# The routed feed-forward part at the end of a token mixer, done chunk by chunk, with one ranking operation per part

### What is the reference?

```python
def _L1_ffn_ref(x, attention_mask, wr, br, w1, b1, w2, b2):
    ...
    weights = (jnp.einsum('bsd,do->bso', x, wr) + br)[..., 0]
    k = max(1, int(CAPACITY * s))
    kk = k - 1 if k > 1 else 1
    _, idx = jax.lax.top_k(weights, k)
    sel_idx = idx[:, :kk]
    sel = jnp.take_along_axis(x, sel_idx[:, :, None], axis=1)
    h = jax.nn.gelu(jnp.einsum('bkd,dh->bkh', sel, w1) + b1)
    y = jnp.einsum('bkh,hd->bkd', h, w2) + b2
    w_sel = jnp.take_along_axis(weights, sel_idx, axis=1)
    y = y * w_sel[..., None]
    ...
    processed = jnp.zeros_like(x).at[batch_idx, sel_idx].set(y)
    return processed + x
```

### What was edited?

Statistics: ScalarE forms the sum and the squared deviation of each tile, three tiles after every second recurrent step; the last three tiles are done after the last step. The deviation's root and the reciprocal are taken for 21 tiles during the last step and for three after it, and ScalarE writes the normed tiles. The turned tokens are copied twice, to partitions 0 to 63 and 64 to 127, and f32 matmuls on two halves of the rows take the place of the split ones. The routing weight of a token is turned from a row to a column by TensorE instead of being picked out by the identity. One ranking operation (`(column - own) > earlier`, where `earlier` holds a tiny negative number for earlier tokens and zero else) takes the place of two. All six chunks are unrolled, and each goes through routing, ranking, feed-forward and bias by itself. The results are finished in two pieces of 12 tiles, behind all ranks, and stored in two pieces. In the last recurrent step VectorE adds the two memories of each product before TensorE sums it (one matmul in place of two), and the sums of the oldest rows come after the third chunk instead of last. The bias-free routing weight is ranked; the biased one scales.

```diff
--- before.py
+++ after.py
...
+        X4_BANKS, FY_BANK = (0, 2), 4
+        WCOL_BANKS = (1, 2)
+        FUP_BANKS = ((5, 6), (3, 7))
+        FINAL = ((0, 12), (12, 24))
+        LEAST = -2.0 ** -126
         SCALE = float(D // HEADS) ** -0.5
...
             out_t = out.rearrange("b s d -> (b s) d").rearrange("(t p) d -> p t d", p=P)
-            for c in range(3):
+            for c, (t0, t1) in enumerate(FINAL):
                 sp.wait_ge(out_ready, c + 1)
-                sp.dma_start(out_t[:, 8 * c:8 * c + 8, :], h[:, 8 * c:8 * c + 8, :]).then_inc(stored, 16)
-            sp.wait_ge(stored, 3 * 16)
+                sp.dma_start(out_t[:, t0:t1, :], h[:, t0:t1, :]).then_inc(stored, 16)
+            sp.wait_ge(stored, len(FINAL) * 16)
...
+            def add_x4(c):
+                pool.wait_ge(norm4_ready, 4 * c + 4)
+                t = tiles4(c)
+                pool.tensor_tensor(h[:, t, :], h[:, t, :], x4_tok[:, t, :], ALU.add).then_inc(x4_added, 1)
+            def add_bias(c):
+                pool.wait_ge(fy_taken, c + 1)
+                t = tiles4(c)
+                pool.tensor_tensor(fy[:, t, :], fy[:, t, :], fb2_sb[:, :].unsqueeze(1).to_broadcast([P, 4, D]), ALU.add)\
+                    .then_inc(fy_biased, 1)
+            for c in range(CHUNKS - 1):
+                add_x4(c)
+            add_bias(0)
+            add_x4(CHUNKS - 1)
+            for c in range(1, CHUNKS):
+                add_bias(c)
...
+            def tile_statistics(q):
+                act.wait_ge(mixo_used, 4 * q + 4)
+                wait(act, tile_squares, 3 * q)
+                for i in range(3):
+                    t = 3 * q + i
+                    act.activation(tile_scratch[:, i, :], h[:, t, :], ACT.Copy, scale=-1.0 / D, accum_out=sum1[:, t:t + 1])\
+                       .then_inc(tile_sums, 1)
+                for i in range(3):
+                    t = 3 * q + i
+                    act.wait_ge(tile_sums, t + 1)
+                    act.activation(tile_scratch[:, i, :], h[:, t, :], ACT.Square, bias=sum1[:, t:t + 1], accum_out=var1[:, t:t + 1])\
+                       .then_inc(tile_squares, 1)
+            def deviations(first, last):
+                act.wait_ge(tile_squares, last)
+                act.wait_ge(eps_set, 1)
+                act.activation(var1[:, first:last], var1[:, first:last], ACT.Sqrt, scale=1.0 / D, bias=eps_sb[:, 0:1]).then_inc(std4_ready, 1)
+            def norm4(first, last):
+                for t in range(first, last):
+                    act.activation(x4_tok[:, t, :], h[:, t, :], ACT.Identity, scale=rstd1[:, t:t + 1], bias=half1[:, t:t + 1])\
+                       .then_inc(norm4_ready, 1)
...
+                if t == IMAGES - 1:
+                    deviations(0, KNOWN)
                 if t:
                     act.wait_ge(u_sum, t)
                     act.activation(UU[:, t, :].rearrange("p (b r) -> p b r", b=2), ps[:, U_BANK:U_BANK + 2, 0:HALF_ROW],
                                    ACT.Copy).then_inc(u_evac, 1)
                 if t:
...
-
-            std(1)
...
+            def take_x4(c):
+                act.wait_ge(x4_turned, c + 1)
+                for half in range(2):
+                    act.activation(x4_cols[D * half:D * half + D, 512 * c + 256:512 * c + 512], ps[0:D, X4_BANKS[1], 256:512], ACT.Copy)                       .then_inc(x4_taken_a, 1)
+            def take_wcols(c):
+                act.wait_ge(wcol_ready, c + 1)
+                for half in range(2):
+                    c0 = 512 * c + 256 * half
+                    act.activation(wcols[:, c0:c0 + 256], ps[:, WCOL_BANKS[half], 0:256], ACT.Copy).then_inc(wcol_taken, 1)
+            def take_fy(c):
+                act.wait_ge(fdown_ready, c + 1)
+                act.activation(fy[:, tiles4(c), :], ps[:, FY_BANK, 0:4 * D], ACT.Copy).then_inc(fy_taken, 1)
+            take_x4(0)
+            tile_statistics(IMAGES // 2 - 1)
+            deviations(KNOWN, TILES)
+            take_wcols(0)
+            for c in range(CHUNKS):
+                for a in range(2):
+                    act.wait_ge(fup_ready, 2 * c + a + 1)
+                    wait(act, fdown_ready, c - 1)
+                    act.activation(fhid[c % 2][:, a, :], ps[:, FUP_BANKS[c % 2][a], :], ACT.Gelu_apprx_tanh, bias=fb1T[:, a:a + 1])\
+                       .then_inc(fgelu_done, 1)
+                if c == 0:
+                    act.wait_ge(rstd4_ready, 2)
+                    norm4(KNOWN, TILES)
+                if c + 1 < CHUNKS:
+                    take_x4(c + 1)
+                if c:
+                    take_fy(c - 1)
+                if c + 1 < CHUNKS:
+                    take_wcols(c + 1)
+            take_fy(CHUNKS - 1)
...
+                joined = t == IMAGES - 1
                 for c in range(reading_chunks(t)):
+                    if joined and c == 3:
+                        sum_old(t, False)
                     m = sums_before(t, True) + c
                     pe.wait_ge(prod_ready, m + 1)
                     n = min(2, t + 1 - 2 * (c + old))
                     for i in range(n):
                         row = SUM_ROWS[m % 3][:, i, :].rearrange("p (c r) -> p c r", c=2)
-                        for memory in range(2):
+                        for memory in range(1 if joined else 2):
                             last = mm(ps[:, HS_BANK, 0:HALF_ROW], ident[:, :], row[:, memory, :],
                                       start=(c == 0 and i == 0 and memory == 0),
-                                      stop=(not old and 2 * c + i == t and memory == 1))
+                                      stop=((joined or (not old and memory == 1)) and 2 * (c + old) + i == t))
                     last.then_inc(summed, 1)
-                if old:
-                    pe.wait_ge(old_read, olds_before(t + 1))
-                    for i in range(2 * old):
-                        row = FOUR_ROWS[:, 4 - 2 * old + i, :].rearrange("p (c r) -> p c r", c=2)
-                        for memory in range(2):
-                            last = mm(ps[:, HS_BANK, 0:HALF_ROW], ident[:, :], row[:, memory, :], start=False,
-                                      stop=(i == 2 * old - 1 and memory == 1))
-                    last.then_inc(old_summed, 1)
+                if old and not joined:
+                    sum_old(t, True)
+            def sum_old(t, closes):
+                old = old_read_chunks(t)
+                pe.wait_ge(old_read, olds_before(t + 1))
+                for i in range(2 * old):
+                    row = FOUR_ROWS[:, 4 - 2 * old + i, :].rearrange("p (c r) -> p c r", c=2)
+                    for memory in range(2):
+                        last = mm(ps[:, HS_BANK, 0:HALF_ROW], ident[:, :], row[:, memory, :], start=False,
+                                  stop=(closes and i == 2 * old - 1 and memory == 1))
+                last.then_inc(old_summed, 1)
             def turn_state(t):
...
+            def turn_x4(c):
+                pe.wait_ge(norm4_ready, 4 * c + 4)
+                wait(pe, x4_taken_v, 2 * c)
+                wait(pe, x4_taken_a, 2 * c)
+                for i in range(4):
+                    last = tr(ps[0:D, X4_BANKS[i // 2], P * i:P * i + P], x4_tok[:, 4 * c + i, :])
+                last.then_inc(x4_turned, 1)
...
+            def weight_columns(c):
+                pe.wait_ge(x4_taken_v, 2 * c + 2)
+                pe.wait_ge(x4_taken_a, 2 * c + 2)
+                wait(pe, wcol_taken, 2 * c)
+                wait(pe, wtok_taken, c)
+                for half in range(2):
+                    rows_, c0 = slice(D * half, D * half + D), 512 * c + 256 * half
+                    last = mm(ps[:, WCOL_BANKS[half], 0:256], fraw[rows_, FWR:FWR + P], x4_cols[rows_, c0:c0 + 256])
+                last.then_inc(wcol_ready, 1)
+            def token_weights(c):
+                pe.wait_ge(wcol_taken, 2 * c + 2)
+                for i in range(4):
+                    t0 = P * (4 * c + i)
+                    last = tr(ps[:, WCOL_BANKS[0], 256 + i:257 + i], wcols[0:1, t0:t0 + P])
+                last.then_inc(wtok_turned, 1)
+            def fup(c):
+                wait(pe, fgelu_done, 2 * c - 2)
                 for a in range(2):
-                    mm_split(ps[:, 2 * e + a, :], fsplit[:, FW1 + P * a:FW1 + P * a + P], xTH3[:, bass.ds(ch * 512, 512)],
...
+            def fdown(c):
+                pe.wait_ge(fgelu_done, 2 * c + 2)
+                wait(pe, fy_taken, c)
+                for i in range(4):
                     for a in range(2):
-                        last = mm(ps[:, 4 + e, D * s:D * s + D], fhid[e][:, a, P * s:P * s + P], w2_sb[:, a, :],
+                        last = mm(ps[:, FY_BANK, D * i:D * i + D], fhid[c % 2][:, a, P * i:P * i + P], w2_sb[:, a, :],
                                   start=(a == 0), stop=(a == 1))
                 last.then_inc(fdown_ready, 1)
...
+            pe.wait_ge(ld_ffn, 16)
+            pe.wait_ge(wr_set, 1)
+            weight_columns(0)
```

(166 more changed lines are left out.)

12 lines of the change are left out of this document (2 added, 10 removed).

### What does the profiler show before the change?

How to read it: one execution, slowest core, us unless ns; L and a number is a source line. 1 busy time by engine, 2 the same in 40 slices (tenths; PEclk the granted TensorE clock), 3 DMA queues, 4 the chain that set the end, 5 groups by cost and what they waited for, 6 DMA issues and landing times.

```text
span 972.7 us, 11043 instructions
## 1 busy us (share of the span) xinstructions
PE 815.8 (84%) x3732; PEld 498.6 (51%) x3732; DVE 764.2 (79%) x1157; ACT 276.0 (28%) x874; POOL 568.0 (58%) x419
## 2 busy tenths in 40 slices
PE   4989999989997788889999888989788887869393
PEld 4977777764442344445544444545444444435373
DVE  2446877764653797789999899999999999892887
ACT  0136766644444432322212113020202000000231
POOL 2000222222445768989998999989897997540101
PEclk9988999989996688978988989899899898989655
DMA  9500000000000000000000000000000000000001
GB/s 156 78 2 1 2 1 1 1 1 1 1 1 0 1 0 0 1 1 0 1 0 1 1 0 1 0 1 1 1 0 1 0 1 0 1 0 0 1 0 32
DMA packets 17654, 7.07 MB, mean 7 GB/s; under 512 B 10076, under 2 KB 17446, under 8 KB 17606
## 3 DMA queue, kind: packets, MB, share of 16 engines
q1 hardware_dynamic: 10950, 3.95, 2.5%
q10 hardware_dynamic: 6400, 2.41, 1.6%
q0 software_dynamic: 256, 0.08, 0.2%
HBM read 5.64 MB, written 0.79 MB: 7 GB/s over the span
## 4 chain that ended last, share of the span: by engine, by line
DVE 29%; PE 11%; POOL 11%; issue 9%; ACT 2%; DVEq 1%; POOLq 0%; ACTq 0%
PE ps L813 10%; POOL prod L521 6%; DVE prod L1649 5%; DVE ps L1652 5%; DVE ps L1655 5%; DVE prod L1639 4%; POOL xn L548 4%; DVE ps L1618 2%; DVE over L1758 1%; DVE tie L1752 1%; DVE ksum L1608 1%; PE ps L817 1%; DVE QE L1662 1%; DVE top L1661 1%; ACT hs L769 0%
## 5 line engine op out<-in xcount | busy, mean ns | idle before, releaser
L813 PE MATMUL ps<-prod,ident 128*128 128x384 f32 x752 | 287.3, 536 | 74.0 <-DVE prod L1639 73.8
L813 PEld LDWEIGHTS ps<-prod,ident 128*128 128x128 f32 x752 | 152.7, 209 | 205.8 <-issue 81.8
L521 POOL TENSOR_TENSOR prod<-keys 128x2304 f32<-128x2304 f32 (+2 forms) x45 | 203.3, 4532 | 1.2
L1639 DVE TENSOR_TENSOR prod<-values,ps 128x1536 f32<-128x1536 f32 (+1 forms) x102 | 164.2, 1620 | 15.1 <-ACT values L787 5.2
L529 POOL TENSOR_TENSOR prod<-keys,QE 128x1536 f32<-128x1536 f32 (+3 forms) x40 | 117.8, 2957 | 9.8 <-DVE ps L1652 9.7
L1618 DVE TENSOR_REDUCE ps<-prod 128x72 f32<-128x2304 f32 (+2 forms) x45 | 102.8, 2289 | 9.0 <-POOL prod L521 8.8
L813 PE MATMUL ps<-xn,ident 128*128 128x384 f32 x272 | 103.9, 535 | 1.7 <-POOL xn L548 1.7
L655 ACT ACTIVATE probs<-ps,negmax 128x192 f32<-128x192 f32 x192 | 78.1, 419 | 47.1 <-DVE negmax L1391 46.8
L813 PE MATMUL ps<-slowT,xT 64*128 64x486 f32 (+3 forms) x224 | 77.6, 604 | 15.1 <-ACT beta L740 15.1
L813 PEld LDWEIGHTS ps<-xn,ident 128*128 128x128 f32 x272 | 56.3, 210 | 51.6 <-issue 20.2
L777 ACT ACTIVATE ps<-QE 128x384 f32<-128x384 f32 x15 | 7.4, 494 | 255.6 <-DVE QE L1662 255.6
(11 more groups left out here) (225 smaller groups left out, 1323.4 us busy)
## 6 DMA issues: line engine op xcount, KB each, us to landing
pixels<-in_x_dram ACTq DMA_DIRECT2D x24, 64.0 KB, 8.2
pixels<-in_x_dram SPq DMA_DIRECT2D x24, 64.0 KB, 7.9
out_dram<-h SPq DMA_DIRECT2D x3, 256.0 KB, 2.6
W_raw<-in_L_ffn_W_dram SPq DMA_DIRECT2D x2, 256.0 KB, 8.7
h<-in_txt_dram ACTq DMA_DIRECT2D x2, 128.0 KB, 7.8
h<-in_txt_dram ACTq DMA_DIRECT2D x1, 256.0 KB, 11.8
W_sb<-in_L_ffn_W_dram SPq DMA_DIRECT2D x1, 256.0 KB, 11.3
tokW_raw<-in_L_tok_W_dram SPq DMA_DIRECT2D x1, 192.0 KB, 3.2
```

What stands on the lines that cost most here:

```text
L521: pool.tensor_tensor(GRAM_ROWS[m % 2][:, 0:n, :], KK[:, 3 * c:3 * c + n, :], by_unit(KK[:, t, :], n), ALU.mult).then_inc(gram_prod, 1)
L813: return pe.matmul(o, lhsT, rhs, start=start, stop=stop)
L1639: dve.tensor_tensor(by_width(SUM_ROWS[m % 3][:, 0:n, :]), by_width(UU[:, first:first + n, :]), over_width(weights[:, first:first + n, :]), ...
```

### How long did it take before?

| | us |
|---|---|
| median of 3 executions (lowest to highest) | 973.61 (970.16 to 974.27) |
| the profiled execution's own time | 974.73 |
| its span | 972.7 |
| busy: PE, DVE, ACT, POOL | 815.8, 764.2, 276.0, 568.0 |

### Faster or slower?

Run time went down by 3.3%.

The changed kernel takes 940.33 us (939.44 to 941.91), against 972.73 us before (the three executions above and one more): 32.4 us less, a ratio of 0.9671, 95% interval 0.9645 to 0.9698. The profiled execution's span is 939.0 us, before 972.7.

The account below looks back on a forecast made before the run. TensorE's sums bound the last step and TensorE paces the last part: start about 895.5 us, six chunks plus ends, finishing and store, ending about 957 us (slow clock) or 935 (fast). Slow weighed more: 23 us less, 951 us, range 937 to 962.

Parts of the forecast that it names:

- VectorE's serial front goes: Last part: norm, turn, split, routing and picking for all tiles on VectorE before any rank disappear; no separate size given.
- Half of the ranking goes: Last part: half of VectorE's ranking, which ended last before, disappears; no separate size given.
- TensorE then sets the pace: Last part, six chunks: TensorE paces them, about 8.6 us a chunk at 1.2 GHz, about 5 us at 2.4 GHz.
- the slow level: TensorE at 1.2 GHz in the last part: end at about 957 us, weighed more than 2.4 GHz, near 935 us.
- the forecast start of the last part: After the last recurrent step: the last part starts at about 895.5 us, against 900.15 us before.
- a sign that the down projection keeps the clock low: Feed-forward: small matmuls behind weight loads kept the clock at 0.50 though TensorE was busy 8.66 of 10 us.
- The half-row matmuls overlap: Chunks: two pairs, 1.13 us for 512 columns, half for 256, overlap at full clock; otherwise, at half clock, 978 us.
- The last state comes 5 us sooner: Last recurrent step: joined products halve 24 TensorE matmuls, VectorE pays about 2.75 us six times; state some 5 us earlier.

### Why was the prediction right, and which term was mis-sized?

The prediction forecast a faster kernel, 951 us in a range of 937 to 962; it is 940.33 us. The main cause of the gain of 32.4 us is that the first rank no longer waits for a norm, split, routing and picking of all tiles on VectorE: it comes 5.7 us behind the last rows instead of 30.6. With the statistics and the norm of all tiles moved back behind the last rows, and ranking, chunks and matmuls as changed, the first rank came after 31.5 us again and the kernel took 960.4 us, 20.1 us more. What the new split, routing and picking are worth alone wasn't tried.

- *VectorE's serial front goes.* Right, and the largest part: in the kernel before, VectorE was busy for 27.86 of the 30.61 us between the last rows and the first rank.
- *Half of the ranking goes.* Right as a condition, not as a cause. In the kernel before, one operation instead of two gave a ratio of 0.997 (0.9937 to 1.0003): VectorE waited 15.08 us for the bias and the feed-forward instead. In the changed kernel, two operations cost 9.9 us, and ranking behind all chunks cost 10.6 us. The parts don't add up to 32.4 us; each is worth what it is with the others in place.
- *TensorE then sets the pace, at 8.6 us a chunk at 1.2 GHz or 5 us at 2.4 GHz, and the slow level weighs more.* The mechanism was right; this weight is the mis-sized term. From the forecast start of the last part, 895.5 us, to its end at 957 or 935 us are 61.5 us at the slow level and 39.5 at the fast one; the last part took 40.6. The clock was at 1.00 from 910 to 925 us, and a chunk took 4.1 to 4.5 us; only the first two pairs of matmuls ran at half clock (2.93 instead of 1.56 us). In the run with one input of a small VectorE product (128x21) taken from PSUM, in which the clock stayed at 0.50 longer, a chunk took 7.7 us. So the chunk was priced about 0.9 us too high at either level as well. The prediction had taken the 0.50 of the old feed-forward, where TensorE was busy for 8.66 of 10 us, as a sign that the down projection keeps the clock low; the same operation took 1.90 us at full clock here. What in the old order kept the clock low while TensorE was that busy stays open.
- *The half-row matmuls overlap.* Right: 1.56 us for two of 512 and two of 256 columns at full clock.
- *The last state comes 5 us sooner.* Wrong: 25.2 us from the coefficients' scaling to the state, before and after. Joining the two memories of each product on VectorE, with the oldest sums moved in front, was worth 5.5 us (the kernel without both took 945.81 us), but the product of 128x21 elements in front of the weighing took 5.01 us, because GpSimd's long product (128x3072, 5.36 us) had begun 0.4 us earlier. The sum had no term for that product, nor for GpSimd's: with the statistics behind the last rows, and so without the small product here, the first joining addition was held up instead (4.33 us), and the last state came 2.4 us sooner, not 5.

The Trainium skill says the same of that product: in "SBUF — State Buffer", section "SBUF: two separate sides", a VectorE operation with two SBUF inputs and a GpSimd operation that reads SBUF lock each other out for a whole instruction. The traces agree: 5.01 us with both inputs in SBUF, 0.18 us with one in PSUM beside the same product of GpSimd.

That the time lies in the range is in part luck, since the two errors have opposite signs: with a last state 5 us sooner, as forecast, and the last part as measured, the time would have been about 935 us, an estimate from 940.33, and below the range.

### What carries over to other kernels?

When a tail waits for one long serial front, moving the front beside earlier work can be worth more than a faster tail: here it was worth 20 us for the statistics, while halved ranking alone ended in a wait for another chain. Before an operation on VectorE is put in front of the work that sets the end, look at what GpSimd does at that moment, and at where both inputs lie; curing one such hold-up can hand it to the next operation, as the joining addition showed with 3.58 us instead of 0.99.

### What did the runs show of the hardware?

Not expected: how far the clock follows TensorE's waits in a tail of 40 us. With all statistics behind the last rows TensorE stood idle (0.00 of 10 us) at a clock of 0.50; with two ranking operations put back into the changed kernel it worked 0.80 of 5 us and the clock fell from 1.00 to 0.67. The Trainium skill, "TensorE: Matmul & The Clock Gate", section "What's actually happening", says that "the default state is throttled, and activity releases the throttle"; these two agree, and the old feed-forward, at 0.50 with TensorE busy for 8.66 of 10 us, isn't explained by it. VectorE's ranking operations show GpSimd too: in the kernel before, one took 3.67 us beside the bias addition (3.41 us) instead of 0.42.
